# A sixth of the edges as a batch of their own, ahead of the rest, in a graph layer on one core

### Which function is being tuned?

```python
# x: 6250 x 256 f32; src, dst: 100000 edges, unsorted in src after the shuffle below
_o = jnp.argsort(dst, stable=True); src = src[_o]; dst = dst[_o]
neighbors_repr = jax.nn.relu(input_matrix[edge_trg] @ fc_w + fc_b)      # one row per edge
aggregated = jax.ops.segment_max(neighbors_repr, edge_src, num_segments=6250)
aggregated = jnp.maximum(aggregated, 0.0)
layer = jnp.concatenate([input_matrix, aggregated], axis=1) @ weights_matrix
x = layernorm(x + layer)
```

### What was edited?

Columns 0 to 127 of the 125 x 800 edge array (16000 edges) become a batch of their own. VectorE sorts it in a 128 x 128 network whose steps alternate with the first levels of the other 84000 edges' sort; h tiles on TensorE and ScalarE are spread between its transposes. It then runs 125 rounds of gather and running maximum (table `early_running_max`), placed between the steps of the last seven levels of the larger sort. 50 gathers into `agg0` (a new 128 x 50 x 256 tile, in which x was kept before) follow them on GpSimd, ahead of the rounds of the larger batch, of which there are 660 in 44 halves of 15 (782 in 46 halves of 17 before). In the tail VectorE takes the maximum of each gathered tile with its tile of `agg0`, three tiles ahead. The sort's buffers move from `ring` to `base`. One more key per partition carries the early batch's last running maximum across partitions into the larger sort (rows appended to `h_rows`).

```diff
+E_COLS = 128
+E_LOG = 7
+E_EDGES = NP * E_COLS
+E_ROUNDS = E_EDGES // P
+E_GROUP = 5
+M_COLS = EC - E_COLS
+M_USED = M_COLS + 1
+M_EDGES = NP * M_COLS + P
-HR = 17
-BODIES = ROUNDS // (2 * HR)
+HR = 15
+BODIES = -(-M_EDGES // (P * 2 * HR))
+ROUNDS = 2 * HR * BODIES
+E_SLOTS = 2 * HR
+E_HOT = 25
+LANE_TURNED = 1
+LANE_BACK = 2
+E_FIRST_STEPS = 8
+E_PER_STEP = 1.5
+MERGED_AHEAD = 3
...
 GpSimd
+            pool.wait_ge(s_e_sort, e_lane_end[2 * E_LOG])
+            pool.dma_start(early_keys_dram.rearrange("(p c) -> p c", c=E_W), e_keys[E_HELD][:, :]).then_inc(s_e_keys_st, 16)
+            pool.wait_ge(s_e_keys_st, 16)
+            pool.dma_start(e_srt[:, :], early_keys_dram[0:E_EDGES].rearrange("(p c) -> p c", c=E_ROUNDS)).then_inc(s_e_srt, 16)
+            for s in range(H_SETS):
+                pool.wait_ge(s_h_st[s], 32 * (GROUPS // H_SETS))
+            pool.wait_ge(s_e_dec, 1)
+            for r in range(E_ROUNDS):
+                if r % E_GROUP == 0 and r >= E_SLOTS:
+                    pool.wait_ge(s_e_acc, r - E_SLOTS + E_GROUP)
+                pool.indirect_dma_start(ring[:, r % E_SLOTS, :], None, h_dram[0:NODES, :],
+                                        bass.IndirectOffsetOnAxis(ap=e_nbr[:, r:r + 1], axis=0)
+                                        ).then_inc(s_e_rows[r // E_GROUP % E_SETS], 16)
+            for q in range(E_SETS):
+                pool.wait_ge(s_e_tab[q], 16 * len(range(q, E_ROUNDS // E_GROUP, E_SETS)))
+            pool.wait_ge(s_e_zero, 16)
+            pool.wait_ge(s_e_cnt, E_CNT_DONE)
+            for t in range(NT):
+                pool.indirect_dma_start(agg0[:, t, :], None, early_table,
+                                        bass.IndirectOffsetOnAxis(ap=e_node_at[:, t:t + 1], axis=0)).then_inc(s_e_agg, 16)
+            pool.wait_ge(s_e_ext, 16)
             with pool.Fori(0, BODIES) as i:
...
 VectorE: the early sort and the first levels of the larger one
+            def e_exchange(low, high, out_low, out_high):
+                nonlocal e_steps
+                exchange(low, high, out_low, out_high).then_inc(s_e_sort, 1)
+                e_steps += 1
...
+            def e_apart(d):
+                now = (e_steps - E_SETUP) % 2
+                dve.wait_ge(s_e_sort, e_steps)
+                e_exchange(*pairs(e_keys[now], d), *pairs(e_keys[1 - now], d))
+            for k in range(1, E_LOG + 1):
+                e_mirrored(k)
+                for e in range(k - 2, -1, -1):
+                    e_apart(1 << e)
...
+            for k in range(E_LOG + 1, 2 * E_LOG + 1):
+                n = k - E_LOG
+                dve.wait_ge(s_e_up, 2 * n - 1)
...
+                e_exchange(pairs(e_fwd_ps, d)[0], e_upper.rearrange("p (a d) -> p a d", d=d), *pairs(e_keys[1 - now], d))
+                for e in range(n - 2, -1, -1):
+                    e_apart(1 << e)
+                for _ in range(LANE_TURNED):
+                    lane_step()
+                dve.wait_ge(s_e_up, 2 * n)
...
+                e_exchange(e_back_ps[:, 0:E_W // 2], e_upper_half, out_low, out_high)
+                for e in range(E_LOG - 2, -1, -1):
+                    e_apart(1 << e)
+                if k < 2 * E_LOG:
+                    for _ in range(LANE_BACK):
+                        lane_step()
...
 VectorE: early one-hots and rounds
+            def e_one_hots(c):
...
+                dve.tensor_tensor(e_hot_p, e_iota_ps.unsqueeze(1).to_broadcast([P, E_HOT, P]),
+                                  e_node_p[:, rounds].unsqueeze(2).to_broadcast([P, E_HOT, P]), ALU.is_equal)
+                dve.tensor_tensor(e_hot_i, e_iota_ps[:, 0:NT].unsqueeze(1).to_broadcast([P, E_HOT, NT]),
+                                  e_node_i[:, rounds].unsqueeze(2).to_broadcast([P, E_HOT, NT]), ALU.is_equal).then_inc(s_e_hot, 1)
+            def early_rounds(n):
+                nonlocal e_round
+                for r in range(e_round, min(E_ROUNDS, e_round + n)):
+                    g, slot = r // E_GROUP, r % E_SLOTS
+                    if r % E_GROUP == 0:
+                        dve.wait_ge(s_e_rows[g % E_SETS], 16 * E_GROUP * (g // E_SETS + 1))
...
+                    dve.scalar_tensor_tensor(out=runmax[:, slot, :], in0=runmax[:, slot - 1 if slot else E_SLOTS - 1, :],
+                                             scalar=e_same[:, r:r + 1], in1=ring[:, slot, :],
+                                             op0=ALU.mult, op1=ALU.max).then_inc(s_e_acc, 1)
+                    e_round = r + 1
...
+            e_due = -E_FIRST_STEPS * E_PER_STEP
             for k in range(LOGW, LOGN + 1):
                 if k > LOGW:
+                    if k - LOGW - 1 in E_COUNT_AFTER:
+                        e_one_hots(E_COUNT_AFTER.index(k - LOGW - 1))
+                    if k == LOGN - 1:
+                        early_node_rows()
...
                     for h in (1, 0):
                         for n in run:
                             half_step(k, h, n)
+                    if k > LOGW:
+                        e_due += E_PER_STEP * len(run)
+                        early_rounds(max(0, int(e_due) - e_round))
+            early_rounds(E_ROUNDS)
...
 VectorE: the tail
+            def merge(g, s, j):
+                n = g * HG + j
+                dve.wait_ge(s_agg[s * HG + j], 8 * (g - s) + 16)
+                dve.tensor_tensor(agg[s][:, j, :], agg[s][:, j, :], agg0[:, bass.ds(n, 1), :].rearrange("p a f -> p (a f)"), ALU.max).then_inc(s_merged, 1)
...
 TensorE: the tail
-                pe.wait_ge(s_agg[s * HG + j], 8 * (g - s) + 16)
+                pe.wait_ge(s_merged, g * HG + j + 1)
```

More of the change, by code:

```diff
@@ L57 @@
 AHEAD = NT - 2 * BODIES
[L58 to L59 removed]
+LANE_TURNED = 1
[3 more added lines that the diff above has]
+MERGED_AHEAD = 3
+TILES_TURNED = 2
+TILES_A_LEVEL = 5
 NORM_AFTER = [[], [], [0], [1, 2], [3, 4]]
@@ L71, in build @@
 def build(nc, x, src, dst, fc_w, fc_b, wm, consts, out):
-    assert NP * NT == NODES and AHEAD >= 2 and NP * EC == EDGES and 2 * HR * BODIES == ROUNDS and EC <= W
+    assert NP * NT == NODES and AHEAD >= 2 and NP * EC == EDGES and M_USED <= W * 3 // 4 and E_EDGES == P * E_ROUNDS
     ctx = ExitStack()
@@ L125, in build @@
         eps = sb("eps", [P, 1], F32)
[L126 to L137, removed]
-        key_bits = keys[1].bitcast(I32)
[L139 to L143, removed]
+        w_diag = bias_rest_all[:, 0:P]
+        w_row = bias_rest_all[:, P:2 * P]
+        carry_t = e_sorted[:, 0:DC * (P + 1)].rearrange("p (c n) -> p c n", c=DC)
+        pre = base[:, NT // 2 * D:NT * D]
+        keys = [pre[:, 0:W], pre[:, W:2 * W]]
+        signed = pre[:, 2 * W:3 * W]
+        upper = pre[:, 3 * W:3 * W + HALF]
+        upper_half = pre[:, 3 * W + HALF:4 * W]
+        src_in = pre[:, 4 * W:4 * W + EC].bitcast(I32)
+        dst_in = pre[:, 4 * W + EC:4 * W + 2 * EC].bitcast(I32)
+        e_pre = pre[:, 4 * W + 2 * EC:4 * W + 2 * EC + 4 * E_W]
+        e_keys = [e_pre[:, 0:E_W], e_pre[:, E_W:2 * E_W]]
+        e_signed = e_pre[:, 2 * E_W:3 * E_W]
+        e_upper = e_pre[:, 3 * E_W:3 * E_W + E_W // 2]
+        e_upper_half = e_pre[:, 3 * E_W + E_W // 2:4 * E_W]
+        e_key_bits = e_keys[1].bitcast(I32)
+        key_bits = keys[1].bitcast(I32)
+        node_f = signed[:, 0:ROUNDS]
+        node_t = pre[:, 3 * W:3 * W + ROUNDS]
+        x_all = agg0
+        H_SETS = 5
+        hg = [runmax[:, s * HG:(s + 1) * HG, :] for s in range(H_SETS)]
         first_rows = ring[:, 20, :]
@@ L169, in build @@
         L_FIRST, CONT, WHOLE, CARRY_ON, OFF, EARLY, ENDS_AT = range(7)
+        s_e_src = sem("early_src_loaded")
+        s_e_dst = sem("early_dst_loaded")
+        s_e_sort = sem("early_sort_steps")
+        s_e_signed = sem("early_signed")
+        s_e_tr = sem("early_sort_transposes")
+        s_e_up = sem("early_upper_copied")
+        s_e_keys_st = sem("early_keys_stored")
+        s_e_srt = sem("early_sorted_loaded")
+        s_e_dec = sem("early_decoded")
+        s_e_rows = [sem(f"early_rows_{q}") for q in range(E_SETS)]
+        s_e_acc = sem("early_rounds_done")
+        s_e_tab = [sem(f"early_table_stored_{q}") for q in range(E_SETS)]
+        s_e_ext = sem("early_lane_ends_stored")
+        s_e_hot = sem("early_onehots_ready")
+        s_e_hot_free = sem("early_onehots_free")
+        s_e_cnt = sem("early_count_steps")
+        s_e_off = sem("early_offsets_ready")
+        s_e_zero = sem("early_zero_row_stored")
+        s_e_agg = sem("early_agg_loaded")
+        s_merged = sem("agg_merged")
         s_src = sem("src_loaded")
@@ L182, in build @@
         s_bias = sem("bias_parts_ready")
-        s_x = [sem(f"x_loaded_{s}") for s in range(2)]
+        s_x = [sem(f"x_loaded_{g}") for g in range(GROUPS)]
         s_wcat = sem("w_cat_ready")
@@ L188, in build @@
         s_h = sem("h_evacuated")
-        s_h_st = [sem(f"h_stored_{s}") for s in range(2)]
+        s_h_st = [sem(f"h_stored_{s}") for s in range(H_SETS)]
         s_sort = sem("sort_steps")
@@ L240, in build, with e_lane_held, e_turned_held @@
```

(205 more changed lines are left out.)

134 lines of the change are left out of this document (93 added, 41 removed).

### What did one profiled run look like?

One profiled execution on the slowest core, in us unless ns is written; L12 is line 12 of the kernel. 1 busy time (PEld: TensorE's weight loads), 2 busy tenths in 40 slices (PEclk: granted clock), 3 DMA queues, 4 the chain that ended last, 5 costly groups with the idle time before them and its releaser, 6 DMA issues. The chain is left out here.

```text
span 1309.3 us, 10134 instructions
## 1 busy us (share of the span) xinstructions
PE 348.0 (27%) x1853; PEld 236.8 (18%) x1853; DVE 800.9 (61%) x1640; ACT 153.7 (12%) x450; POOL 811.5 (62%) x851
## 2 busy tenths in 40 slices
PE   4745434312121212121212121111111121212396
PEld 3633322201010101010101010101011010101274
DVE  7989998755555554555455555555555554556375
ACT  2322221000000000000000000000000000000066
POOL 2000000777777777777777777777777777777574
PEclk9956675555555555555555555555555555555599
DMA  5601102566666666666666666566666666666456
GB/s 144 186 2 40 39 20 68 179 220 202 232 210 212 209 217 210 216 204 221 203 222 199 224 199 227 201 221 206 217 213 211 214 208 217 207 225 198 140 170 193
DMA packets 80142, 240.44 MB, mean 184 GB/s; under 512 B 17999, under 2 KB 25534, under 8 KB 80126
## 3 DMA queue, kind: packets, MB, share of 16 engines
q0 software_dynamic: 39984, 109.24, 29.2%
q1 hardware_dynamic: 40006, 130.63, 27.0%
q10 hardware_dynamic: 136, 0.40, 0.1%
HBM read 124.24 MB, written 115.95 MB: 183 GB/s over the span
## 5 line engine op out<-in xcount | busy, mean ns | idle before, releaser
L401 POOL DMA_INDIRECT ring<-h_rows,nbr_now x782 | 755.2, 966 | 443.5 <-issue 238.0
L942 DVE SCALAR_TENSOR_TENSOR runmax<-runmax,same_now,ring 128x256 f32<-128x256 f32 x782 | 381.4, 488 | 440.7 <-DMA ring<-h_rows,nbr_now 419.3
L553 PE MATMUL tp<-hot_i,hot_p 128*128 128x50 bf16 x782 | 40.9, 218 | 720.0 <-DVE hot_i L919 720.0
L553 PEld LDWEIGHTS tp<-hot_i,hot_p 128*128 128x128 bf16 x782 | 34.8, 119 | 752.2 <-DVE hot_i L919 752.2
L917 DVE TENSOR_TENSOR hot_p<-bp,node_p 128x2176 bf16<-128x2176 f32 x46 | 111.3, 2420 | 4.9 <-issue 4.3
L531 PE MATMUL mm_ps<-w_cat,xt 128*125 128x256 f32 x200 | 103.5, 671 | 23.0 <-ACT xt L454 23.0
L743 DVE TENSOR_TENSOR ring<-ring 128x256 f32<-128x256 f32 (+5 forms) x238 | 106.1, 446 | 3.5
L744 DVE TENSOR_TENSOR ring<-ring 128x256 f32<-128x256 f32 (+5 forms) x238 | 105.2, 442 | 0.0
L454 ACT COPY xt<-xt_ps 128x250 f32<-128x250 f32 x150 | 54.7, 369 | 362.9 <-PE xt_ps L425 312.5
L651 ACT COPY nbr_now<-nbr 128x17 int32 (+1 forms) x46 | 9.4, 206 | 544.2 <-DVE runmax L942 543.2
L531 PEld LDWEIGHTS mm_ps<-w_cat,xt 128*125 128x125 f32 x200 | 57.7, 320 | 52.0 <-ACT xt L454 42.5
(11 more groups left out here) (120 smaller groups left out, 342.2 us busy)
## 6 DMA issues: line engine op xcount, KB each, us to landing
running_max<-runmax SPq DMA_DIRECT2D x92, 640.0 KB
running_max<-runmax SPq DMA_DIRECT2D x46, 512.0 KB
running_max<-runmax SPq DMA_DIRECT2D x46, 384.0 KB, 3.1
ring<-h_rows,nbr_now POOLq DMA_INDIRECT x782, 3.1
x_again<-in_x SPq DMA_DIRECT2D x50, 125.0 KB
runmax<-in_x SPq DMA_DIRECT2D x10, 560.0 KB
h_rows<-runmax SPq DMA_DIRECT2D x10, 560.0 KB
out_y<-base SPq DMA_DIRECT2D x10, 560.0 KB
```

Of the source, the lines that this page charges most:

```text
L401: pool.indirect_dma_start(ring[:, h * HR + r, :], None, h_dram, bass.IndirectOffsetOnAxis(ap=nbr_now[:, h, r:r + 1], axis=0)).then_inc(s_r ...
L553: ins = pe.matmul(cnt_ps, hot_p[:, h, r, :], hot_i[:, h, r, :], start=False, stop=False, skip_group_check=True)
L942: dve.scalar_tensor_tensor(out=runmax[:, slot, :], in0=runmax[:, slot - 1 if slot else 2 * HR - 1, :], scalar=same_now[:, h, r:r + 1], in1 ...
```

### How fast was the old version?

| | before |
|---|---|
| median of 3 runs | 1311.7 us |
| profiled execution, time / span | 1311.07 us / 1309.3 us |
| VectorE (DVE) busy | 800.9 us (61%) |
| GpSimd (POOL) busy | 811.5 us (62%) |
| TensorE (PE) busy | 348.0 us (27%) |
| ScalarE (ACT) busy | 153.7 us (12%) |

### What did the forecast say?

VectorE, sorting to about 222 us, then GpSimd, gathering, were taken as the bounds. Sort 143 us later, less GpSimd's net 92 (155 saved, 63 put back), plus about 5 in the tail: 1368 us, range 1338 to 1394.

### What happened to the run time?

The edit cost 1.8% of the run time.

The changed kernel takes 1335.81 us (median of 4 runs, 1335.59 to 1336.69) against 1311.65 us before: ratio 1.0185, 95% interval 1.0168 to 1.0203. It is slower by 24 us.

A forecast was written before the change was run, and what follows sets the result against it.

The forecast's parts named there:

- The 50 gathers: On GpSimd, gathers from the early table follow the sort and hold up the main rounds: about 63 us.
- The rounds taken out: In GpSimd's main stretch, 782 rounds become 660, 122 fewer at 1.27 us a gather: 155 us saved.
- The slip of the sort: On VectorE, full during the sort, the work moved there ends the sort about 143 us later.
- 105 early exchanges: In VectorE's early sort, exchanges of two 64-wide operations, each waiting for the last, at 0.4 us: 42 us.
- waits at the early transposes: In the early sort, waits at the 14 transposes, with h tiles queued on TensorE: 15 us.
- one-hots: On VectorE during the sort, one-hots at 2.42 + 1.03 us per 17 rounds: 25 us.
- decoding and node positions: Decoding and node positions, moved into VectorE's sort stretch, add 6 us.
- 125 early maxima: On VectorE during the sort, maxima at 0.49 us each plus their hand-over: 64 us.
- the larger sort's first ten levels, on fewer columns: In the larger sort on VectorE, narrower lanes give back 9 us.
- The tail: In the tail, merges of 0.4 us each, mostly in VectorE's gaps, add about 5 us.
- The way to the other side: 0.2 us exchange pairs, maxima every 0.3 us, hidden transposes: sort slips about 80 us, time about 1305; chance of faster 0.06.

### Why was the prediction right in the direction and too high by 32 us?

The kernel became slower because two things that were put ahead of the main rounds cost more than the rounds taken out. 122 main rounds fewer gave 158.7 us back. Sort and early maxima ended 116.2 us later on VectorE; from there to the first main gather 60.8 us more passed, nearly all of it in the 50 gathers from the early table; the tail grew by 6.2 us. That is +24.5 us of span, and 24 us of time. The forecast was 1368 us, range 1338 to 1394; measured were 1335.8 us, just under the range.

**The 50 gathers: right, in part by two omissions that cancel.** The forecast said that early rounds paced at 1.5 a step end only with the sort, so that the gathers which need their last store follow it on GpSimd, about 63 us. They ran from 340.65 to 403.40 us, 62.8 us, and from 380 to 400 us no other engine did anything. The forecast left out the 3.2 us until the first of them starts, and it did not take off the 5.2 us that passed there before the change; hence 60.8. With one gather in place of 50 the main rounds started 53.8 us earlier and the kernel took 1287.03 us, 48.8 us less. The other 7 us or so are the keys of the larger sort, which came back later than before, since SyncE stores them behind the last early maxima; the gathers cover this. With all 50 kept and only the pace changed to 2 rounds a step, the kernel took 1303.43 us, 32.4 us less and 0.6% faster than before the change (ratio 0.9943, 0.9926 to 0.9959). So these gathers, by where they stand, make the difference between a gain and a loss.

**The rounds taken out: right.** 155 us were forecast for 122 rounds at 1.27 us a gather; measured 158.7, since a main gather took 1.264 us on average in the changed kernel and 1.270 before.

**The slip of the sort: the term that was mis-sized.** The forecast had the work that moves onto VectorE end the sort 143 us later; measured 116. That is 27 of the 32 us by which the forecast was too high. The mechanism holds: VectorE was full there, and with 95 of the 125 early maxima cut to 2 columns the end of the sort and all behind it moved up by 25.0 us (1315.03 us, 20.8 us less). The sizes, each operation counted from its start to the start of VectorE's next one:

| term of the slip (us) | forecast | measured | how measured |
|---|---|---|---|
| 105 early exchanges | 42 | 41 | 0.39 us each |
| waits at the early transposes | 15 | 4.5 | VectorE's idle time there |
| one-hots | 25 | 24 | five pairs of 4.77 us |
| decoding and node positions | 6 | 6 | 3.45 + 2.72 us |
| 125 early maxima | 64 | 59 | 0.47 us each |
| the larger sort's first ten levels, on fewer columns | -9 | -10 | 58.5 us in place of 68.3 |
| earlier start | not in it | -4 | clearing, key operations and the waits among them: 5.3 us in place of 9.6 |
| waits at the larger sort's transposes, last seven levels | not in it | -4 | its exchanges take 137.9 us in place of 142.2 |
| sum | 143 | 116 | |

Three steps failed, all to the same side. The largest is the wait at the 14 early transposes, 15 us forecast for h tiles queued on TensorE and 4.5 measured. Between the last early exchange ahead of each transpose and the first behind it 22.8 us passed in all; the exchanges of the larger sort that stand between filled 18.3 of them. Second, the forecast priced each maximum at its duration plus a hand-over, 0.51 us. That is right where the next operation is the next maximum, which needs it (0.51 or 0.52 us from start to start in 55 of 67 cases). Where another operation follows, as for 57 of the 125, nearly always an exchange, it starts 0.40 us after the maximum, although the maximum takes 0.47 us. Third, two gains were put at nothing. VectorE sat idle 4.9 us until the sources were there before the change, and after it, with the early columns loaded by themselves, the first key operation starts at 3.13 us without a wait. And in the last seven levels VectorE's waits at the larger sort's own transposes fell from 4.4 to 0.4 us; early maxima and one-hots now stand between its steps there.

The Trainium skill ("VectorE: DVE Perf Modes", section on the TRN2 errata) gives an fp32 operation of two tensors (N + 151) / 0.96 ns. The trace agrees on durations: by that rule 224 ns for 64 columns, measured 220 to 239; 424 ns for 256, measured 417 to 419. The distance from one start to the next is shorter, 0.34 us for 256 columns here.

**The tail: right.** 5 us were forecast for the maxima against the early tile, 6.2 measured. With them on 2 columns the tail was 89.6 us long, as before the change, though the kernel's time fell only by 2.9 us, since its rounds ended 3.2 us later.

**The way to the other side did not come.** It asked for exchanges at 0.2 us, a maximum every 0.3 us and free transposes. Only the last of the three came near.

What stays open: the stretch of the 660 main gathers is 834.5 us in the changed kernel and 836.6 to 839.5 us in its four variants, with nothing changed in it. It makes up for most of the gap between what a variant moved at the start of the rounds and what it gained in time. The difference lies in the number of gathers that take over 1 us, 55 against 71 to 85; why that number changes is not shown.

### What carries over to other kernels?

Work that is moved into an idle engine's time brings along its last step: look where that last step (here 50 gathers that need the very last store) stands in its engine's order, and pace the rest so that it ends before the stretch it hides under. A pacing constant can decide whether such a change wins; here 2 rounds a step for 1.5 was worth 32 us. What is added to an engine whose instructions overlap is priced by the distance from its start to the next one's, and that depends on whether the next one needs its result: here 0.40 or 0.51 us for the same maximum.

### What did the runs show of the hardware?

GpSimd's gathers were slower beside VectorE operations that read both tensors from SBUF (above all the exchanges of the sort, the running maxima and the tail's maxima). The same kind of gather (128 rows of 256 floats) took 1077 ns on average beside the sort, with VectorE busy 38.8 of 40 us, and single ones 5.17 and 2.10 us; the 50 behind the sort took 950 ns each with a steady 0.30 us between them. With the 50 moved partly under the sort by the faster pace they took 1008 ns: 1029 ns on average for the 29 that started before the sort's last exchange ended, 946 for the next four. Taken over the traces of all six kernels, 2108 indirect gathers had no such operation beside them: 945 to 947 ns on average in each kernel, and two of them over 1 us. 3106 gathers had one: 979 to 1009 ns on average, and 817 of them over 1 us. Beside the one-hots alone, which read one of their tensors from PSUM, a gather took 945 to 947 ns. One run tests it. The gathers of the tail, before the change, with the maxima against the early tile added, and with these maxima on 2 columns:

```profile
L419 POOL DMA_INDIRECT ring<-running_max,node_at x50 | 47.3, 947 | 19.8 <-issue 10.4
...
L536 POOL DMA_INDIRECT ring<-running_max,node_at x50 | 48.1, 962 | 19.7 <-issue 11.6
...
L536 POOL DMA_INDIRECT ring<-running_max,node_at x50 | 47.3, 945 | 19.7 <-issue 11.6
```

None, 7 and none of the 50 took over 1 us. The Trainium skill ("SBUF — State Buffer", section on the two sides of SBUF) says that a VectorE operation with two SBUF inputs contends with a GpSimd operation that reads SBUF for a pair of ports that the two engines share. The trace agrees in direction, 962 against 945 ns with nothing but the width of these maxima changed, and a gather's row numbers lie in SBUF; that this port is the cause no run here shows, nor why the two single ones took so long.

The gap of 0.30 us in front of each gather was the same in the loop of the main rounds and in the unrolled gathers: 1.25 us was the least distance of two gathers wherever GpSimd had nothing to wait for.
